# Unread identity matmuls in TensorE's pauses, in a fused two-layer transformer kernel

### Which function is being tuned?

```python
    h = _L0_tok_ref(x, ...)                      # image patches to tokens
    h = jnp.concatenate([h, txt], axis=1)        # 16 x 96 x 192
    h = h + _L0_attn_ref(_layernorm(h, axis=-1), ...)
    h = h + _L0_ffn_ref(_layernorm(h, axis=-1), ...)
    h = h + _L1_attn_ref(_layernorm(h, axis=-1), ...)
    h = h + _L1_ffn_ref(_layernorm(h, axis=-1), ...)

    # _L0_ffn_ref: routing counts, then dispatch
        prio = jnp.cumsum(mask, axis=1) * mask - 1
        dispatch = jax.nn.one_hot(prio_se, C, dtype=x.dtype)
        expert_in = jnp.einsum('gsec,gsd->egcd', dispatch, xg)
    # _L1_ffn_ref: the soft mixture
        logits = jnp.einsum('bmd,dnp->bmnp', Xn, sp)
        D = jax.nn.softmax(logits, axis=1)
        C = jax.nn.softmax(logits.reshape(b, m, n * p), axis=2).reshape(b, m, n, p)
        X_tilde = jnp.einsum('bmd,bmnp->bnpd', Xn, D)
        H = jax.nn.gelu(jnp.einsum('bnpd,ndh->bnph', X_tilde, W_down) + b_down[None, :, None, :], approximate=False)
        Y_tilde = jnp.einsum('bnph,nhd->bnpd', H, W_up) + b_up[None, :, None, :]
        Y = jnp.einsum('bnpd,bmnp->bmd', Y_tilde, C)
```

### Which lines change?

A new helper issues f32 matmuls of the 128x128 identity with the first columns of the constants into a PSUM bank that nobody reads afterwards. It stands at six places of TensorE's list, with no wait of its own. Nothing else moves.

```diff
+            def keep_busy(bank, wide, times=1):
+
+                for _ in range(times):
+                    nc.tensor.matmul(PS[:, bank, 0:wide], ident, cst[:, 0:wide], start=True, stop=True)
...
             dispatch_tails(0)
+            keep_busy(0, 384)
             free(xeT=4)
             count_choices(3)
+            keep_busy(0, 256)
             dispatch(2)
...
             key_products(3)
+            keep_busy(0, 512, 2)
             turn_soft(2)
+            keep_busy(0, 256)
             linear_outputs(3)
             soft_logits(2)
...
             turn_soft(3)
+            keep_busy(2, 512)
             soft_logits(3)
+            keep_busy(2, 512, 3)
             soft_inputs(3)
```

### What does the profiler show before the change?

One profiled execution on the slowest core, in us unless ns is written; L12 is line 12 of the kernel. 1 busy time (PEld: TensorE's weight loads), 2 busy tenths in 40 slices (PEclk: granted clock), 3 DMA queues, 4 the chain that ended last, 5 costly groups with the idle time before them and its releaser, 6 DMA issues. The chain is left out here.

```text
span 372.1 us, 8648 instructions
## 1 busy us (share of the span) xinstructions
PE 339.2 (91%) x3654; PEld 248.3 (67%) x3654; DVE 207.2 (56%) x643; ACT 97.9 (26%) x188; POOL 40.7 (11%) x87
## 2 busy tenths in 40 slices
PE   4899859999899889999999999999999998979685
PEld 3776446788567436785966858668867676758485
DVE  3917446699998983234333343333446367686644
ACT  1223613665543341011010110101021233312230
POOL 8503220210101102000000000000111110110100
PEclk9999969999999899999999999999999999995858
DMA  7959940000000004999099140000000000000004
GB/s 268 341 126 268 271 106 2 4 4 4 2 4 2 3 0 96 187 188 245 16 222 202 45 127 0 3 0 0 2 2 0 2 3 0 3 2 0 0 3 127
DMA packets 27044, 26.75 MB, mean 72 GB/s; under 512 B 4379, under 2 KB 23197, under 8 KB 27005
## 3 DMA queue, kind: packets, MB, share of 16 engines
q1 hardware_dynamic: 26108, 25.60, 28.8%
q10 hardware_dynamic: 896, 0.59, 0.7%
HBM read 24.91 MB, written 1.28 MB: 70 GB/s over the span
## 5 line engine op out<-in xcount | busy, mean ns | idle before, releaser
L701 PEld LDWEIGHTS banks<-sb_wo_sl,sb_attn_hidT_attn 128*128 128x128 f32 x384 | 62.2, 190 | 5.6 <-issue 4.9
L701 PE MATMUL banks<-sb_wo_sl,sb_attn_hidT_attn 128*128 128x192 f32 x384 | 64.5, 328 | 0.0
L1703 DVE COPY sb_w_tok_e_out<-banks 60x384 f32<-60x384 f32 x32 | 17.8, 555 | 49.8 <-PE banks L701 49.3
L683 PE MATMUL banks<-sb_tok_xeT,sb_wi_sl 128*128 128x480 f32 x96 | 40.1, 567 | 1.1 <-ACT sb_tok_xeT L1202 1.1
L1217 ACT ACTIVATE sb_attn_hidT_attn<-banks 128x480 f32<-128x480 f32 x24 | 13.7, 571 | 102.8 <-PE banks L688 102.8
L1693 DVE TENSOR_SCALAR sb_attn_hidT_attn<-banks 128x480 f32<-128x480 f32 x24 | 15.8, 658 | 27.8 <-PE banks L688 25.9
L683 PEld LDWEIGHTS banks<-sb_tok_xeT,sb_wi_sl 128*128 128x128 f32 x96 | 18.0, 190 | 18.9 <-issue 17.0
L472 PE MATMUL banks<-sb_tok_xeT 128*32 128x193 f32 (+1 forms) x512 | 24.8, 328 | 0.8 <-DMA sb_tok_xeT<-in_xhalo 0.8
L472 PEld LDWEIGHTS banks<-sb_tok_xeT 128*32 128x32 f32 (+1 forms) x512 | 17.1, 109 | 6.7 <-issue 4.1
L688 PE MATMUL banks<-sb_tok_xeT,sb_wi_sl 64*128 64x480 f32 x96 | 21.5, 580 | 0.0
L594 PE MATMUL banks<-sb_w_v,sb_xrT 97*32 97x96 f32 x512 | 14.9, 269 | 4.3 <-issue 4.3
(11 more groups left out here) (238 smaller groups left out, 543.8 us busy)
## 6 DMA issues: line engine op xcount, KB each, us to landing
sb_wo_sl<-in_wo SPq DMA_DIRECT2D x8, 576.0 KB, 7.3
sb_tok_xeT<-in_xin SPq DMA_DIRECT2D x8, 448.0 KB, 5.6
sb_onehot_combT<-route_rows SPq DMA_DIRECT2D x6, 512.0 KB, 9.4
sb_wi_sl<-in_wi SPq DMA_DIRECT2D x8, 288.0 KB, 4.7
sb_wi_sl<-in_wi SPq DMA_DIRECT2D x24, 96.0 KB, 4.8
sb_xn<-route_rows SPq DMA_DIRECT2D x4, 512.0 KB, 11.0
sb_w_tok_e_out<-in_wtok SPq DMA_DIRECT2D x2, 960.0 KB, 7.0
sb_attn_hidT_attn<-route_rows SPq DMA_DIRECT2D x2, 512.0 KB, 12.7
```

What stands on the lines that cost most here:

```text
L683: nc.tensor.matmul(PS[:, HID_BANKS[f], 0:SLOTS], wi_sl[:, q, f * 128:(f + 1) * 128], xeT[:, 0, e].rearrange("k g c -> k (g c)"), start=Tru ...
L701: mm = nc.tensor.matmul(PS[:, 4 + j // 2, j % 2 * D:(j % 2 + 1) * D], hidT[:, e % 2, f, j * 128:(j + 1) * 128], wo_sl[:, q, f], start=(f = ...
L1703: ve.tensor_copy(e_out[64 * (e % 2):64 * (e % 2) + CAP, hf * 4 + z:hf * 4 + z + 3:2, e // 2], PS[64 * z:64 * z + CAP, 4 + hf, 0:2 * D].rea ...
```

### What were the times without the change?

| what | value |
|---|---|
| executions of the kernel | 374.36, 370.70, 370.23 us |
| profiled execution: its own time, its span | 373.86 us, 372.1 us |
| mean granted TensorE clock over the span | 0.957 |
| TensorE matmuls (PE) busy | 339.2 us, 91% |
| weight loads (PEld) busy | 248.3 us, 67% |
| VectorE (DVE) busy | 207.2 us, 56% |
| ScalarE (ACT) busy | 97.9 us, 26% |

### What happened to the run time?

The edit saved 1.5% of the run time.

| | before | with the change |
|---|---|---|
| median of 20 executions each | 372.03 us | 366.69 us |
| lowest to highest | 369.93 to 376.56 us | 362.56 to 370.92 us |
| ratio, 95% interval | | 0.9852 [0.9825, 0.988] |
| profiled execution: its own time, its span | 373.86, 372.1 us | 362.56, 360.8 us |
| its mean granted TensorE clock | 0.957 | 0.991 |

The kernel became 1.5% faster: 5.3 us in the medians, 5.9 us in the means (372.32 and 366.40 us). The ratio leaves out executions more than 1.5% above the fastest of their kernel, while medians, means and spreads take in all. The two profiled executions differ by 11.3 us, because the one of before lies in the upper half of its executions and the one of after is the fastest of its twenty.

The account below looks back on a forecast made before the run. The prediction took TensorE's order together with its clock for the bound; 0.8 us in dispatch, 3.9 and 3.4 us in two slow rear stretches made about 8 us, less a little: 363.0 us, range 360.8 to 367.0 us.

Parts of the forecast that it names:

- What bounds the place: Where the change acts: TensorE's order together with its clock, granted at 0.50 in the rear after two pauses.
- The terms of the sum: Dispatch about 0.8 us, first slow rear stretch about 3.9 us, second 3.4 us; together about 8 us.
- The last term: Second slow rear stretch: soft inputs 1.3 us, hidden, slot and token matmuls about 2.4, less 0.3 overrun: 3.4 us.
- The step that failed: Rear: clock at 0.50 for about 10 us after the 2.26 us pause, about 9 us after the 2.49 us one.
- the expected 8 us: Routing and rear: the total saving forecast from dispatch and both slow stretches, about 8 us.
- a little off: Whole sum: a small, unstated deduction from about 8 us for a stretch that may still dip.
- The way to the other side: Filled pauses: clock falls anyway, fillers take twice their time, some 4 us lost, about 375 us; slower by over 1%: 0.05.

Follow-up runs that it names:

- rear only: Only the four filler groups of the rear left, the two of the routing removed, against the kernel before: median 365.64 us of 4, ratio 0.9839 [0.9752, 0.9927].

### Why was the prediction right, and 3.7 us too low?

**The main cause.** The gain is TensorE's clock, and the larger part of it is the clock behind the last logits. There TensorE pauses about 2.5 us for VectorE's softmax weights, and in all four traces in which that pause was not filled with wide matmuls (512 columns) the granted clock fell to 0.50 (half of full speed, 1.2 in place of 2.4 GHz); from the last logits to the last output these took 15.70 to 17.38 us. In all four traces with it filled the clock stayed full and the stretch took 12.77 or 12.78 us. The same added matmuls, only 8 columns wide, gave nothing (ratio 1.0012 [0.9954, 1.007]). With the fillers around the last logits alone the ratio was 0.987 [0.9803, 0.9937]; with those around the turn of group 2's rows, ahead of the last linear projection, alone 0.9917 [0.9864, 0.997]; with both and none in the routing 0.9839 [0.9752, 0.9927], as much as the whole change (0.9852 [0.9825, 0.988]). In the means of all executions these are 3.7, 1.9, 5.9 and 5.9 us: the two parts add up to about the whole. The first two rest on 6 and 12 executions, and their intervals overlap; that the last logits weigh more is what the traces say, below.

**What bounds the place: right.** The prediction took the half clock behind pauses for the bound. Soft inputs went from 2.87 to 1.47 us, the last projection from 4.21 to 2.23 us, and nothing but the clock had changed for them.

**How near, and by what luck.** The prediction took 370.7 us for the kernel before, the median of three executions; that of twenty is 372.03 us. Of the 3.7 us by which 363.0 us was too low, 1.3 us are this, and 2.4 us are a gain of 5.3 in place of 7.7 us. The measured 366.69 us lies only 0.3 us inside the upper bound of 367.0 us.

**The terms of the sum: right for the execution they were read from.** 0.8 us in the routing, 3.9 us in the first and 3.4 us in the last slow stretch were forecast. Between fixed marks the traces give 0.77 us for the routing (from the start of `dispatch_tails(0)` to the first expert matmul), 3.66 us for the first rear stretch (from the last key products, just ahead of the fillers around `turn_soft(2)`, to the last logits) and 4.17 us for the last (from the last logits to the last token output). The prediction had over 5 us of faster matmuls in the first stretch, of which VectorE's chain would pass on 3.9. In the two traces the heads went from 2.63 to 1.60, the logits from 0.87 to 0.54, the projection from 4.21 to 2.23 and the soft inputs from 2.77 to 1.55 us. That is 4.6 us less, and 0.9 us of that didn't arrive. Two waits that before doesn't have are behind most of it: 0.42 us for ScalarE's copy ahead of the projection, and 0.26 us for VectorE ahead of the turn of group 3's rows. The last term was too small: the three fillers overrun their pause by 0.13 us and not 0.3, and the hidden, slot and token matmuls gave 2.9 and not 2.4 us.

**The step that failed: "for about 10 us after the pause of 2.26 us and again for about 9 us after the pause of 2.49 us", taken as what every execution does.** The pauses are in every execution, the falls are not. Without wide fillers the dispatch was slow in one of five traces. The first rear stretch took 20.05, 17.42, 17.39 and 16.40 us in four traces, the last of them at full clock, with the pause shortened to 1.73 us by the narrow matmuls. The last stretch took 16.95, 17.38, 15.70 and 15.70 us in its four. The mean excess over the filled time, in routing, first and last stretch, is 0.77/5 = 0.15 us, (3.67 + 1.04 + 1.01 + 0.02)/4 = 1.4 us and (4.17 + 4.60 + 2.92 + 2.92)/4 = 3.7 us, together 5.2 us; the medians of 20 executions differ by 5.3 us and their means by 5.9 us. So few traces can't fix that sum to a tenth, and so close an agreement is luck, but it shows where the expected 8 us went: they were the gain against one of the worse executions of before.

The executions' clocks say the same. Of 36 further executions of the kernel before, 17 had a mean clock of 0.956 to 0.961 and took 374.3 us in the mean; the other 19, at 0.966 to 0.981, took 370.2 us. The changed kernel's 24 took 366.3 us in the mean: 8.0 us less than the first group and 3.8 us less than the second. The profiled execution of before, at 0.957 and 373.86 us beside a median of 370.7 us, belonged to the first. That it lay 3.2 us above the median could be seen beforehand, and a sum from its rows should have been scaled down; the prediction took only "a little off".

That the same program falls at other places from one execution to the next fits a rule of the Trainium skill ("TensorE: Matmul & The Clock Gate", "Part 1: The HAM clock gate"): the activity monitor's window is free-running and doesn't start with the kernel, so the number of slow matmuls at the start of the same kernel varies with where in the window the first one lands. The page says this of a kernel's start and not of later falls. The traces here agree in what they show (3.4 us at half clock in the first rear of one, about 10 us in that of another, none in a third); the window itself is seen in none of them.

**The way to the other side: didn't occur.** By it the clock falls all the same and the fillers take twice their time, for 375 us. In no trace did the clock fall behind a place filled with wide matmuls.

**What is left, and what is open.** The changed kernel still spread from 362.56 to 370.92 us. Two traces of it differ by 4.69 us ahead of `dispatch_tails(0)` and by 0.01 us from there to the last token output. In that front every trace has a slow stretch between 33 and 62 us which no filler addresses; in the two traces of the changed kernel they add up to 6.8 and 10.2 us at half clock. TensorE was busy there for 3.8 us longer in the slower trace and idle for only 0.9 us longer: an input DMA on which ScalarE waited 2.07 us (0.34 in the other) led to a pause of 2.87 us on TensorE, behind which three groups of matmuls took 6.39 in place of 3.47 us. Whether fillers would help there was not tried, and why the input comes later in one execution than in another stays open. It was not tried either whether the narrow matmuls helped to keep the clock of the first rear stretch in their one trace, or whether that was the luck of that execution. The two fillers of the routing may be worth a few tenths of a microsecond in the mean; the comparisons here can't show that.

### What carries over to other kernels?

Where TensorE waits about 2.5 us for another engine on the chain that ends last, unread matmuls as long as the pause can hold its clock for the matmuls behind it. Less arrives where the chain runs on through another engine: 4.6 us of faster matmuls gave 3.7 us in the first stretch here. Fill the pause with columns, not with instructions, and no further than the wait lasts, since what overruns delays the matmuls behind (0.13 us here). Before pricing such a change from one profile, compare that execution's time and mean clock with the others: what a slow stretch in it costs must be multiplied by the share of executions that show it. Price it by the matmuls that run in it, not by its length: what of it lies over a pause costs nothing.

### What did the runs show of the hardware?

A pause of 2.49 us, behind 0.54 us of logits and another pause of 0.94 us, ended in half clock in all three traces in which it stood wholly open, and also in the one with 8-column matmuls in it (0.83 us of them and 1.73 us of pause). One of 2.26 to 2.27 us ended in half clock in the three traces in which it stood open, for about 10 us in one and 3.4 us in two. The nine added f32 matmuls of 8 columns didn't keep the clock in the last stretch, though they took their places in the list: the two ahead of group 2's turn, four instructions, were busy for 0.61 us, where 512 columns make it 1.98 us. And a filled pause makes the rest strikingly repeatable: 237.20, 237.19 and (rear only) 237.17 us from the start of `dispatch_tails(0)` to the last output, in three executions whose fronts differ by up to 4.69 us.
